# First expert's rows stored whole instead of accumulated, and two gathers moved between the experts

**Profiler page.** One profiled execution on the slowest core, in us unless ns is written; L12 is line 12 of the kernel. 1 busy time (PEld: TensorE's weight loads), 2 busy tenths in 40 slices (PEclk: granted clock), 3 DMA queues, 4 the chain that ended last, 5 costly groups with the idle time before them and its releaser, 6 DMA issues.

```text
span 614.7 us, 11432 instructions
## 1 busy us (share of the span) xinstructions
PE 402.3 (65%) x3594; PEld 325.2 (53%) x3594; DVE 440.0 (72%) x1661; ACT 284.8 (46%) x546; POOL 305.9 (50%) x207
## 2 busy tenths in 40 slices
PE   6898788999888788799100001333498999989300
PEld 6787788965877788665100000222365777767300
DVE  4877877799488887599788888888968877261100
ACT  3687740066699630066445444000266777764000
POOL 0566820048488820048200000477778788887774
PEclk9998999999899999999555555555599999999755
DMA  7689507499878216889899600011224455543332
GB/s 160 130 207 270 119 14 156 115 244 258 198 149 150 56 37 145 236 221 258 279 332 333 209 0 1 17 50 50 50 53 75 69 74 75 69 69 31 30 30 21
DMA packets 87012, 77.44 MB, mean 126 GB/s; under 512 B 15022, under 2 KB 83954, under 8 KB 86706
## 3 DMA queue, kind: packets, MB, share of 16 engines
q1 hardware_dynamic: 68474, 49.18, 33.4%
q0 software_dynamic: 11264, 8.40, 10.5%
q10 hardware_dynamic: 7224, 19.23, 10.3%
HBM read 52.27 MB, written 39.39 MB: 149 GB/s over the span
## 4 chain that ended last, share of the span: by engine, by line
PE 33%; DVE 22%; issue 16%; POOL 11%; DMA 8%; ACT 6%; ACTq 1%; SPq 1%; DVEq 1%; POOLq 0%
PE banks L912 8%; PE banks L1054 6%; PE banks L1041 6%; POOL out L1643 6%; PE banks L838 4%; PE banks L934 3%; POOL small L1621 3%; DMA xin<-in_x 3%; ACT xn L642 3%; PE banks L944 2%; DVE xn L1359 2%; PE banks L824 2%; DMA ring<-toeplitz 1%; DVE xn L1417 1%; DVE place L1469 1%
## 5 line engine op out<-in xcount | busy, mean ns | idle before, releaser
L1631 POOL DMA_INDIRECT hid<-kept,index x64 | 67.0, 1046 | 114.8 <-DVE index L1473 95.9
L1120 DVE BATCH_NORM_STATS2 stats<-hid 120x6 f32<-120x128 f32 (+1 forms) x512 | 104.9, 278 | 19.5 <-ACT hid L633 19.1
L1643 POOL DMA_INDIRECT out<-hid,index x64 | 101.4, 1585 | 28.1 <-issue 18.1
L1621 POOL TENSOR_TENSOR small<-small,powers 120x16 f32<-120x16 f32 x16 | 46.1, 2900 | 97.6 <-DVE small L1138 92.2
L838 PE MATMUL banks<-const,xt 128*120 128x128 f32 x512 | 74.9, 293 | 11.0 <-ACT xt L628 10.6
L718 ACT ACTIVATE xt<-banks 128x480 f32<-128x480 f32 x64 | 36.4, 571 | 95.8 <-PE banks L934 94.4
L838 PEld LDWEIGHTS banks<-const,xt 128*120 128x120 f32 x512 | 64.9, 194 | 19.6 <-ACT xt L628 13.5
L1583 POOL TENSOR_TENSOR small<-small,powers 120x16 f32<-120x16 f32 x16 | 47.3, 2954 | 44.7 <-DVE small L1138 44.7
L912 PE MATMUL banks<-xn,ring 122*120 122x128 f32 x512 | 59.2, 276 | 11.6 <-issue 3.7
L912 PEld LDWEIGHTS banks<-xn,ring 122*120 122x120 f32 x512 | 57.7, 189 | 13.2 <-issue 9.0
L1054 PE MATMUL banks<-w_ring,xn 128*128 128x128 f32 x512 | 61.2, 280 | 1.8 <-DVE hid L1529 1.8
(11 more groups left out here) (203 smaller groups left out, 745.9 us busy)
## 6 DMA issues: line engine op xcount, KB each, us to landing
kept<-out ACTq DMA_DIRECT2D x1, 15008.0 KB, 51.4
xin<-in_x SPq DMA_DIRECT2D x28, 480.0 KB, 6.6
out<-hid SPq DMA_DIRECT2D x14, 960.0 KB, 11.3
w_ring<-in_L_ffn_W SPq DMA_DIRECT2D x16, 256.0 KB, 3.5
ring<-toeplitz SPq DMA_DIRECT2D x32, 112.5 KB
toeplitz<-ring SPq DMA_DIRECT2D x6, 545.0 KB, 11.5
out<-hid SPq DMA_DIRECT2D x2, 784.0 KB
xin<-in_x SPq DMA_DIRECT2D x4, 384.0 KB
```

Source lines behind the costliest of these rows:

```text
L1120: ins = dve.bn_stats(stats[:, slot, b, :], hid[:, bass.ds(c * HB + b, 1), :].rearrange("p a k -> p (a k)"))
L1621: pool.tensor_tensor(small[:, c % 2, 4, :], small[:, c % 2, 2, :], powers[0:L, :], ALU.pow).then_inc(rstd2_ready, 1)
L1631: pool.indirect_dma_start(found[:, n, :], None, kept, bass.IndirectOffsetOnAxis(ap=index[:, n:n + 1], axis=0)).then_inc(found_in[e], 16)
L1643: pool.indirect_dma_start(rows, bass.IndirectOffsetOnAxis(ap=index[:, n:n + 1], axis=0), adds[:, n, :], None, compute_op=ALU.add, oob_is_e ...
```

**Timings so far.**

- time, median of three runs: 621.44 us (614.71 to 622.22)
- profiled execution: 616.55 us, span 614.7 us
- busy: TensorE, VectorE, ScalarE, GpSimd: 65%, 72%, 46%, 50%
- 64 gathers on GpSimd: 67.0 us busy, 1046 ns each
- 64 scatters on GpSimd: 101.4 us busy, 1585 ns each
- share of the scatters in the chain that ended last: 6% of the whole span

**Task.**

```python
# inside: x is _layernorm(h), N = 32 * 938 rows of D = 128, E = 8 experts, C = CAP = 1024
logits = x_flat @ Wr
probs = jax.nn.softmax(logits, axis=0)
vals, idx = jax.lax.top_k(probs.T, C)
selected = x_flat[idx]
h = jax.nn.gelu(jnp.einsum('ecd,edf->ecf', selected, W1) + b1[:, None, :], approximate=False)
out_e = jnp.einsum('ecf,efd->ecd', h, W2) + b2[:, None, :]
weighted = vals[..., None] * out_e
output = jnp.zeros_like(x_flat).at[idx.reshape(-1)].add(weighted.reshape(-1, Dd))
# outside: h = h + output
```

**Patch.** For expert 0, VectorE adds the gathered rows (`found`) after the multiplication by the weight, and the scatter writes the sum over the rows of `out` without accumulation. For the other experts nothing changes in the arithmetic. 54 gathers instead of 56 are issued in front of the first scatters, and so ten instead of eight stand between the experts: two after each of experts 0 to 4.

```diff
-FOUND_FIRST = 56
+FOUND_FIRST = 54
 FOUND_BETWEEN = 2
...
                 dve.wait_ge(down_copied, 2 * e + g + 1)
                 dst = adds[:, e * SLOT_TILES + 4 * g:e * SLOT_TILES + 4 * g + 4, :]
-                dve.tensor_tensor(dst, dst, weight[:, e, 4 * g:4 * g + 4].unsqueeze(2).broadcast_to([P, 4, D]),
-                                  ALU.mult).then_inc(adds_ready, 1)
+                factor = weight[:, e, 4 * g:4 * g + 4].unsqueeze(2).broadcast_to([P, 4, D])
+                if e:
+                    dve.tensor_tensor(dst, dst, factor, ALU.mult).then_inc(adds_ready, 1)
+                else:
+                    dve.tensor_tensor(dst, dst, factor, ALU.mult).then_inc(dve_own, own.one())
+                    dve.wait_ge(dve_own, own.all())
+                    dve.tensor_tensor(dst, dst, found[:, 4 * g:4 * g + 4, :], ALU.add).then_inc(adds_ready, 1)
...
                     n = e * SLOT_TILES + m
-                    pool.indirect_dma_start(rows, bass.IndirectOffsetOnAxis(ap=index[:, n:n + 1], axis=0),
-                                            adds[:, n, :], None, compute_op=ALU.add, oob_is_err=True,
-                                            bounds_check=ROWS * FRAMES - 1).then_inc(added, 16)
+                    at_rows = bass.IndirectOffsetOnAxis(ap=index[:, n:n + 1], axis=0)
+                    if e:
+                        pool.indirect_dma_start(rows, at_rows, adds[:, n, :], None, compute_op=ALU.add, oob_is_err=True,
+                                                bounds_check=ROWS * FRAMES - 1).then_inc(added, 16)
+                    else:
+                        pool.indirect_dma_start(rows, at_rows, adds[:, n, :], None, oob_is_err=True,
+                                                bounds_check=ROWS * FRAMES - 1).then_inc(added, 16)
```

**Effect.** The edit cost 2.2% of the run time.

The kernel after the change takes 632.52 us (629.65 to 640.26) where the one before takes 618.94 us (613.63 to 622.22), each the median of ten runs. The ratio is 1.0224 with a 95% interval of 1.0176 to 1.0272: about 14 us more. It is a ratio of means over the fast runs, without the one slow run after the change (640.26 us). The profiled execution after took 633.38 us, span 631.6 us, against 616.55 and 614.7 us.

What follows compares the result with a forecast made beforehand. GpSimd's indirect transfers were taken to bound the stretch. Store and gather savings were lost at expert 1, and expert 5's later scatters added 12.9 us to runs of 615 to 622 us: 632 us forecast, range 626 to 637.

Steps and rivals of the forecast that it cites:

- The saving of the stores is lost in a wait: GpSimd, expert 0: plain stores save up to 5 us, two fewer gathers 2.5; both lost, expert 1's scatters start at 485.93 us.
- strongest other way: Expert 1: its adds come earlier by the full 7 us, giving about 627 us; within 2%, an outcome given 0.46.
- The additions on VectorE fit into its later wait: VectorE, expert 0: added operations of about 1.4 us in all fit into its later wait of 2.09 us.
- The last gather moves 17.8 us, behind expert 4's scatters: GpSimd's queue: expert 7's last gather moves from 538.36 to about 556.2 us, 17.8 us later.
- Expert 5's scatters start 12.9 us later: GpSimd at expert 5: scatters start at 569.95 us instead of 557.06, after VectorE's longer wait for expert 7's last gather.
- The pace behind it stays: Experts 5 to 7: they keep their pace behind the later start of expert 5's scatters.
- TensorE's reserve at expert 6 holds, though a lower clock eats some us of it: TensorE, 17.8 us late, had 10 us in hand at expert 6; a lower clock after its pause eats some us.
- a real gain would need the gathers out of VectorE's way: VectorE, expert 7: a real gain would need expert 7's gathers out of VectorE's way; faster was given 0.02.

**Why the prediction was right.**

It named the direction, the size and the mechanism: 632 us forecast, 632.52 us measured. The main cause of the measured outcome is that the last gather of expert 7 now stands behind expert 4's scatters in GpSimd's queue. Against expert 1's first scatter it is issued 17.6 us later. VectorE's wait for it grows from 10.54 to 28.23 us and TensorE's from 1.06 to 18.75 us, while work of experts 5 and 6 stands ready behind it in their queues. Expert 5's scatters start 12.7 us later by it. Three kernels show it. Moving two gathers in the kernel before, and nothing else, gives a ratio of 1.0164 (1.0121 to 1.0207). The whole change with four gathers behind expert 0, so that the last one is again behind expert 3, gives 1.0015 (0.9979 to 1.0052). The stores and additions alone give 1.0035 (0.9996 to 1.0074).

What was forecast is 12.9 us more, and the stage of the experts takes 12.98 us more in the profiled executions. That the times agree within 1 us is luck in part: ten runs of one kernel are spread over 9 to 11 us. And the interval of the ratio, 1.0176 to 1.0272, has 2% inside it, so the runs do not decide between the forecast's two likely outcomes, within 2% (0.46) and slower by more (0.52).

Point by point:

- **The saving of the stores is lost in a wait: right.** A plain indirect store took GpSimd 0.99 us (median) against 1.56 us for an accumulating one. The forecast "5 us less" was a little high: with the idle time between, the eight start 1.38 us apart on average instead of 1.87, so about 3.9 us. GpSimd's wait ahead of expert 1 grew from 1.77 to 8.34 us in the change. Expert 1's scatters depend on TensorE and VectorE, whose products are ready no sooner. So the forecast's strongest other way, that these scatters start up to 7 us earlier and the time is about 627 us, did not happen: they start 24.66 us after VectorE takes up the second half of expert 0's product, where it was 24.15 us.
- **The additions on VectorE fit into its later wait: nearly.** The forecast put their cost at nothing. VectorE's wait for TensorE was 2.09 us and 1.50 us is left of it, but from its collect (the addition of the bias to a product's second half) for expert 0 to that for expert 1, 22.26 us pass instead of 21.76. It is 22.34 us with the stores and additions alone and 21.76 us with the gathers alone, so the additions cost 0.5 us. The traces show the way. VectorE prepares expert 2 later by the additions, and ScalarE starts to normalise it 8.48 us after expert 0's collect instead of 7.14. ScalarE's later copy for TensorE's next up product then ends at 480.41 us, and that product starts at 480.51 us, 14.54 us after the collect instead of 14.11.
- **The last gather moves 17.8 us, behind expert 4's scatters: right.** Counted from expert 1's first scatter the last gather was issued at 52.43 us before and at 70.00 us after, 17.57 us later.
- **Expert 5's scatters start 12.9 us later: right.** It was 12.70 us (83.83 against 71.13 us after expert 1's first scatter). Of the gather's 17.6 us only this much arrives, since expert 5's weighted rows had been ready early before: VectorE's multiplication by the weight began at 550.55 us, while the scatters had to wait for those of expert 4 to land, until 557.06 us. Less the 1.6 us that a first scatter starts after its multiplication, that is a reserve of 4.9 us, and it is used up first. These 1.6 us, which the forecast took over from expert 1, came out as 1.59 us (572.87 to 574.46).
- **The pace behind it stays: right.** From expert 5's first scatter to the last one 47.74 us pass against 47.97 us.
- **TensorE's reserve at expert 6 holds, though a lower clock eats some us of it: right in outcome, the clock's part sized too high.** The forecast saw 10 us in hand at expert 6, of which TensorE's later work takes a part and the clock some us of the rest. VectorE's multiplication for expert 6 began 10.85 us ahead of its scatters before (563.71 and 574.56 us) and 4.64 us ahead after (587.35 and 591.99). Of these 6.2 us only some 1.3 come from the clock: TensorE's down product behind the pause took 6.76 us instead of 5.44. The rest is that TensorE's work moved by 17.6 us and the scatters by only 12.7.

The granted clock of TensorE in the change, by stretches (columns: stretch, its length, busy time and count of TensorE's matmuls, weight loads, VectorE, ScalarE and GpSimd, then the clock, the DMA share and GB/s):

```profile
530.00:551.00 21.00, 21.00 (x122) 15.00 (x120) 2.06 (x4) 10.09 (x20) 17.51 (x12) 1.00 0.54 86
551.00:569.00 18.00, 0.19 (x1) 0.00 (x0) 5.27 (x32) 0.76 (x2) 8.78 (x7) 0.60 0.27 28
...
572.00:579.00 7.00, 6.69 (x33) 6.72 (x34) 2.13 (x5) 3.70 (x6) 3.93 (x3) 0.54 0.18 14
579.00:583.00 4.00, 4.00 (x15) 2.04 (x14) 0.69 (x1) 2.98 (x4) 3.39 (x3) 1.00 0.44 41
```

TensorE stood still in the second stretch. It came back near 0.5, which is 1.2 GHz, and was at 1.00, 2.4 GHz, when the next product began. That is a cost, but here it falls into the reserve.

The chain of waits after the change leads through TensorE for this stretch, up to a scatter at 599.44 us:

```profile
572.31 6.76 PE banks L1054 x32
...
589.95 7.16 PE banks L1054 x64
597.17 0.57 issue
597.93 0.69 DVE hid L1544
598.62 0.61 DVEq L205
599.44 1.55 POOL out L1650
```

It must not be read as TensorE bounding the end. GpSimd's timeline has only the usual 0.30 us of idle time ahead of the scatter at 599.44 us, as ahead of its neighbours; a signal of VectorE merely fell next to it. That signal belongs to expert 7's rows, whose first scatter starts only at 609.17 us, after 2.59 us of waiting for expert 6's to land. The waits that moved are those of GpSimd ahead of expert 5, 12.85 us, and of VectorE ahead of expert 7, 28.23 us.

A second look at the order: when VectorE prepared expert 7 only after expert 5 was weighed, expert 5's scatters were back at their old distance (71.27 us after expert 1's), but the kernel still ran at 1.0100 (1.0067 to 1.0132) of before. TensorE's transposes for expert 7 wait 18.75 us for the same gather, ahead of expert 6's down product. So the late gather holds two queues, and freeing one gives back 5.5 us of the stage. The forecast said that a real gain would need the gathers out of VectorE's way; this run shows that VectorE's alone is not enough.

What is not settled: the measured ratio of 1.0224 is 13.9 us, and the stage as profiled is 12.98 us longer, of which 0.5 us are the additions. The remaining 1 us is within the interval. The profiled executions also differ by 4.2 us ahead of the stage, where no instruction was changed. In the six profiled executions TensorE's first counting matmul, well ahead of the experts, starts at 304.3 to 310.5 us. It is latest, 5.8 us later than before, with the two gathers moved alone; yet over five runs that kernel is only some 10 us slower than before, while 5.8 us and the 12.03 us of its stage would make 18. So this is taken for the variation of runs; what causes it is open.

**What to carry to other kernels.**

When transfers are moved in one engine's queue, ask first who consumes the last of them and what stands behind that consumer in its own queue: here two gathers of 1.3 us each cost 12 to 13 us, because two engines stopped for them with other work ready behind the wait. Look for a wait that is already there (10.54 us for this gather before the change): it means that there is no slack, and every microsecond of delay goes on from it until another reserve takes it up. And a faster transfer ahead of a wait on another engine saves nothing; free time such as the 8.34 us ahead of expert 1 is the place for work that must be done anyway, which is where two more gathers cost nothing.

**What the runs showed of the hardware.**

Accumulation has a price in GpSimd's own time: an indirect transfer of 128 rows of 512 bytes took GpSimd 0.95 us as a gather (0.97 to 1.03 us among the scatters), 0.99 us as a plain store and 1.56 us as an accumulating one, each the median. The queue of software-generated transfers handled 11264 packets before and 10368 after, 896 fewer for the eight stores, with the same 8.40 MB. What the packets cost in the memory is not shown.
